# TensorE's queue of an expert-slot stage, written out as 71 slots and as a loop of eight

## The chip, the cores and the metric

One core of a Trainium2 chip runs the kernel. The metric is the device time of one execution in microseconds (us). The engines are TensorE (PE, with its weight loads as PEld), VectorE (DVE), ScalarE (ACT), GpSimd (POOL) and SyncE (SP). Each works through its own list of instructions, in order, and waits for the others by semaphores. A "q" behind an engine's name (PEldq) marks instructions of its sequencer: waits, register operations, branches and DMA issues.

## The reference, cut to what matters

The input is x of 128 x 256 x 128 in float32. Of every block of 128 tokens the 16 with the highest score are kept, so 4096 tokens of 128 values are left. They pass an attention layer (retention with 8 heads) and then a mixture of 8 experts, of which each token uses the two best:

```python
h = top 16 tokens of each block of 128                  # 4096 x 128
h = h + attention(layernorm(h))
xn = layer_norm(layernorm(h))                           # with ln_g, ln_b
top_p, top_i = top_k(softmax(xn @ Wg), 2)
o_e = gelu(xn @ W1[e] + b1[e]) @ W2[e] + b2[e]          # 128 -> 512 -> 128, for 8 experts
out = h + layer_norm(layernorm(h) + sum over the two experts of conf * o_e)
```

The change is in the line of `o_e`.

## The kernel before, in words

The kernel has three stages. First it scores and gathers the tokens. Then the mix stage does the attention and the routing for eight groups of four tiles of 128 tokens. Its schedule `mix_schedule` (L284) writes out steps -2 to 2, runs steps 3 to 5 as a loop on every engine (L288), and writes out the rest. It leaves each token twice in a table `routed` in memory, sorted by expert, each expert's rows padded up to whole tiles of 128.

Then comes the stage of the expert slots. A slot is one tile of 128 rows that belong to one expert. There are SLOTS = 71 slots: 64 tiles' worth of rows and up to 7 more for padding. Which rows a slot takes and which expert it has is known only on the chip. A small table `table` in SBUF holds it: the first row of slot n at n, its expert number at 128 + n. For each slot:

- SP (L351 to L359) reads the slot's row from the table and loads the tile into `xin`, four buffers deep. It runs as a loop of four slots, by `repeat` (L293, the loop itself is L298).
- TensorE turns the tile (`turn_slot`, L1101), a transpose against the identity.
- ScalarE (L570) copies it out as `xT` with the layer norm's scale and shift (L575). Its part runs as a loop of four slots too.
- VectorE (L898) reads the expert number and copies that expert's up weights and bias to `w1_now` (L901).
- TensorE multiplies four times, 128 to 512 (`up`, L1107, matmuls on L1113), into one PSUM bank.
- ScalarE applies bias and gelu in four instructions (L583), each of which counts up the semaphore `s_hid`.
- TensorE multiplies four times, 512 to 128 (`lower`, L1117, matmuls on L1122). The weights `w2_s` stay in SBUF for all experts, so the address holds the expert number, in a register, and register operations on L1122 work it out.
- VectorE adds the bias (L916), and GpSimd scatters the rows to `pairs` (L447), again one instruction stream written out for 71 slots, as VectorE's is.

TensorE's order is written out by hand (L1126 to L1137): in the turn of slot s it turns slot s + 2, loads the expert number of slot s + 1, does the up products of slot s + 1 and then the down products of slot s. The expert number comes by `value_load` (L1099): a load from SBUF into a register (TENSOR_LOAD), a register operation and an assertion of its range. Its waits are: for the tile (`s_xin`), for the turned copies (`s_xTc`, L1104 and L1108), for the copied weights (`s_w1`), for the gelu of two slots before, which frees the bank (`s_hid`, L1111), for the gelu of this slot (`s_hid`, L1118), and for VectorE's read of the result (`s_y`, L1120). A wait may be an instruction of the sequencer (EVENT_SEMAPHORE) or be carried by the next instruction: the first register operation of L1122 carries the one on the gelu.

A matmul of float32 shows as two records of the profile, each with its weight load, so the four products of a slot show as 8 matmuls and 8 weight loads; a transpose shows as one of each.

After the slots the results are loaded back, combined and normed.

Of the kernel before, what the change touches and what calls it, by code (L numbers as in the profile page):

```python
# [28 lines left out]
P = 128  # L29
B, S, D = 128, 256, 128  # L30
# [9 lines left out]
E, HID = 8, 512  # L40
# [4 lines left out]
SLOTS = 2 * TILES + E - 1  # L45
# [45 lines left out]
ds = bass.ds  # L91
# [3 lines left out]
def program(nc, x, tok_w, tok_b, wq, wk, wv, wg, wo, gn_w, gn_b, ffn_wg, w1, b1, w2, b2,  # L95
# [7 lines left out]
    with ExitStack() as ctx:  # L103
        def sb(name, shape, dt=F32):
            return ctx.enter_context(nc.sbuf_tensor(name, shape, dt))

        def ps(name, shape):
            return ctx.enter_context(nc.psum_tensor(name, shape, F32))

        def sem(name):  # L110
            return ctx.enter_context(nc.semaphore(name))
# [4 lines left out]
        ident = cst[:, C_ID:C_ID + P]  # L116
# [10 lines left out]
        w2_s = sb("w2_s", [P, E, HC, D])  # L127
# [71 lines left out]
        table = sb("table", [1, 2 * P], I32)  # L199

        xin = sb("xin", [P, 4, XW])
        dest = sb("dest", [P, 4], U32)
        xT = sb("xT", [P, 2, P])
        w1_now = sb("w1_now", [P, 2, HID + HC])
        hid = sb("hid", [P, 2, HC, P])
# [17 lines left out]
        bank = [ps(f"bank{i}", [P, 512]) for i in range(4)]  # L223
# [30 lines left out]
        s_xin = [sem(f"s_xin{u}") for u in range(4)]  # L254
        s_pairs = [sem(f"s_pairs{u}") for u in range(4)]
        s_dest = sem("s_dest")
        s_xt, s_xTc, s_w1, s_up, s_hid, s_down, s_y = (sem(n) for n in ("s_xt", "s_xTc", "s_w1", "s_up", "s_hid", "s_down", "s_y"))
# [10 lines left out]
        down = [pscore[:, i].rearrange("p a b -> p (a b)") for i in range(2)]  # L268
# [24 lines left out]
        def repeat(eng, step, count, unroll):  # L293

            last = (count - 1) // unroll
            for u in range(unroll):
                step(0, u)
            with eng.Fori(1, last) as i:  # L298
                for u in range(unroll):
                    step(i, u)  # L300
            for u in range(count - last * unroll):
                step(last, u)

        def exists(n, count):

            return not isinstance(n, int) or 0 <= n < count

        def ahead(i, u, by, unroll):

            i, u = i + (u + by) // unroll, (u + by) % unroll  # L310
            return i * unroll + u, i, u
# [150 lines left out]
        def _(act):  # L462
# [123 lines left out]
            def slot(i, u):  # L586
                n, _, v = ahead(i, u, 2, 4)
                if exists(n, SLOTS):
                    xT_out(n, v)
                n, _, v = ahead(i, u, 1, 4)  # L590
                if exists(n, SLOTS):
                    hidden(n, v)
# [364 lines left out]
        def _(pe):  # L957
# [134 lines left out]
            for k in range(2):  # L1092
                last = pe.matmul(ps_c[0:1, k * P:(k + 1) * P], slot_cols[:, k:k + 1], ident, start=True, stop=True)
            last.then_inc(s_tab, 1)
            pe.wait_ge(s_wbig, 16 * (2 * E + 1))
            pe.wait_ge(s_tabT, 1)

            def expert_of(n):
                return pe.value_load(table[0:1, P + n:P + n + 1], min_val=0, max_val=E - 1)  # L1099

            def turn_slot(n):  # L1101
                pe.wait_ge(s_xin[n % 4], 16 * (n // 4 + 1))
                if n >= 2:
                    pe.wait_ge(s_xTc, n - 1)  # L1104
                pe.transpose(bank[n % 2][:, 0:P], xin[:, n % 4, 0:D], ident).then_inc(s_xt, 1)  # L1105

            def up(n):  # L1107
                pe.wait_ge(s_xTc, n + 1)  # L1108
                pe.wait_ge(s_w1, n + 1)
                if n >= 2:  # L1110
                    pe.wait_ge(s_hid, (n - 1) * HC)  # L1111
                for c in range(HC):
                    last = pe.matmul(bank[2 + n % 2][:, c * P:(c + 1) * P], w1_now[:, n % 2, c * P:(c + 1) * P], xT[:, n % 2, :],  # L1113
                                     start=True, stop=True)
                last.then_inc(s_up, 1)

            def lower(n, e):  # L1117
                pe.wait_ge(s_hid, (n + 1) * HC)  # L1118
                if n >= 2:
                    pe.wait_ge(s_y, n - 1)  # L1120
                for c in range(HC):
                    last = pe.matmul(down[n % 2][:, 0:D], hid[:, n % 2, c, :], w2_s[:, ds(e, 1), c, :].rearrange("p a d -> p (a d)"),  # L1122
                                     start=(c == 0), stop=(c == HC - 1))
                last.then_inc(s_down, 1)

            turn_slot(0)  # L1126
            turn_slot(1)
            expert = expert_of(0)
            up(0)
            for s in range(SLOTS):  # L1130
                if s + 2 < SLOTS:
                    turn_slot(s + 2)
                if s + 1 < SLOTS:
                    expert_next = expert_of(s + 1)
                    up(s + 1)
                lower(s, expert)
                expert = expert_next  # L1137

            for g in range(G):
                pe.wait_ge(s_part1, g + 1)  # L1140
# [28 lines left out]
```

## Time and profile before

| | us |
|---|---|
| median of 3 runs | 495.18 |
| lowest and highest | 492.12, 499.52 |
| the profiled execution | 497.09 |
| its span, first to last instruction | 495.2 |

The profiled execution is one run with the hardware profiler on. Its span is 1.9 us shorter than its time; the rest lies around the program. Over the span TensorE is busy 61% of the time, its weight loads 50%, VectorE 58%, ScalarE 49% and GpSimd 49%, and the mean granted clock of TensorE is 0.849 of full speed. These shares are means over the stages: in the expert slots, about 297 to 444 us of the span, they are other than in the stages before and after. Times in the rows below are us from the start of the span, durations us unless ns is said.

### The profile page before, as it was taken

The numbers are of one execution on the slowest core, as the hardware profiler recorded it, in microseconds if no ns is written. First come the engines' busy times: TensorE is split into PE (matmuls) and PEld (weight loads), VectorE is DVE, ScalarE is ACT, GpSimd is POOL, SyncE is SP. The second block draws the span as 40 slices with busy tenths as digits, with TensorE's granted clock in tenths as the row PEclk, the third lists the DMA queues.
The fourth block names the chain that finished last, engine by engine and source line by source line (L and its number), as shares of the span: only waits on it lengthen the run. The fifth ranks groups of instructions, "written<-read, shape, count | busy, mean of one in ns | idle before, by whom it ended". The sixth has DMA issues, their size and how long they took to land.

```text
span 495.2 us, 10150 instructions
## 1 busy us (share of the span) xinstructions
PE 301.8 (61%) x2481; PEld 245.2 (50%) x2481; DVE 285.7 (58%) x1355; ACT 244.5 (49%) x718; POOL 240.2 (49%) x232
## 2 busy tenths in 40 slices
PE   0000056787188867874433109999999999984571
PEld 0000024554166554653422009999999999971110
DVE  0999587885458678777542552333333343332895
ACT  1370032534365565554243107777777777752553
POOL 3434540337814665765777542554545445550332
PEclk9999997988596797977755558999999999995877
DMA  5987397001000100101001121222222222217412
GB/s 240 365 313 305 130 347 218 23 1 54 32 2 2 42 16 27 38 18 34 32 27 43 53 75 45 63 66 64 68 62 66 63 65 66 62 33 239 140 52 81
DMA packets 35257, 45.47 MB, mean 92 GB/s; under 512 B 5594, under 2 KB 29311, under 8 KB 33166
## 3 DMA queue, kind: packets, MB, share of 16 engines
q1 hardware_dynamic: 28224, 33.87, 20.1%
q0 software_dynamic: 5344, 10.53, 6.5%
q10 hardware_dynamic: 1646, 0.55, 0.5%
q8 instruction: 20, 0.33, 0.2%
q14 instruction: 23, 0.19, 0.1%
HBM read 33.82 MB, written 11.57 MB: 92 GB/s over the span
## 4 chain that ended last, share of the span: by engine, by line
PE 32%; DVE 20%; POOL 16%; issue 12%; DMA 8%; ACT 6%; DVEq 4%; SPq 1%; ACTq 0%; POOLq 0%
PE bank L1113 14%; PE pscore L1122 10%; DVE xring L674 7%; POOL hsel L389 6%; POOL routed L397 5%; ACT hid L583 2%; DVE stats L702 2%; DVE prob L735 2%; POOL rstd L377 2%; DMA xring<-x 2%; PE bank L966 2%; DMA routed<-xrow,pos 2%; DMA hsel<-x,index 1%; PE bank L1105 1%; PE pscore L1143 1%
## 5 line engine op out<-in xcount | busy, mean ns | idle before, releaser
L447 POOL DMA_INDIRECT pairs<-yslot,dest x71 | 73.7, 1038 | 81.9 <-DVE dest L911 76.0
L583 ACT ACTIVATE hid<-bank,w_now 128x128 f32<-128x128 f32 x284 | 81.0, 368 | 37.1 <-PE bank L1113 37.1
L1113 PE MATMUL bank<-xT,w_now 128*128 128x128 f32 x568 | 78.8, 283 | 5.2 <-ACT hid L583 4.3
L1122 PE MATMUL pscore<-w_s,hid 128*128 x568 | 75.4, 276 | 0.4 <-ACT hid L583 0.4
L1113 PEld LDWEIGHTS bank<-xT,w_now 128*128 128x128 f32 x568 | 70.6, 196 | 8.5 <-issue 7.7
L397 POOL DMA_INDIRECT routed<-xrow,pos x64 | 62.8, 982 | 22.5 <-issue 17.5
L1122 PEld LDWEIGHTS pscore<-w_s,hid 128*128 128x128 f32 x568 | 69.5, 193 | 0.6 <-issue 0.6
L377 POOL TENSOR_TENSOR rstd<-var,halves 128x4 f32<-128x4 f32 (+1 forms) x24 | 29.7, 1236 | 67.8 <-DVEq L934 30.6
L674 DVE CUSTOM_DVE_ANT_0 xring<-xring,tokw 128x128 f32<-128x128 f32 x208 | 55.3, 330 | 12.0 <-DMA xring<-x 12.0
L901 DVE COPY w_now<-w_s 128x516 f32 x71 | 30.6, 431 | 45.6 <-issue 45.6
L916 DVE TENSOR_TENSOR yslot<-pscore,b_s 128x128 f32<-128x128 f32 x71 | 20.7, 291 | 50.6 <-PE pscore L1122 50.6
L389 POOL DMA_INDIRECT hsel<-x,index x32 | 34.4, 1075 | 22.5 <-DVE index L697 13.5
L735 DVE TENSOR_TENSOR prob<-pscore,cst 128x1024 f32<-128x1024 f32 x32 | 37.6, 1216 | 4.1 <-PE pscore L972 3.9
L575 ACT ACTIVATE xT<-bank,lnb,lng 128x128 f32<-128x128 f32 x71 | 33.1, 466 | 11.7 <-PE bank L1105 11.5
L505 ACT ACTIVATE ln<-hsel,nm,rstd 128x128 f32<-128x128 f32 (+1 forms) x32 | 13.2, 482 | 41.5 <-DVE nm L713 41.5
L966 PE MATMUL bank<-cst,xhat 128*128 128x128 f32 x32 | 8.7, 427 | 35.2 <-ACT xhat L548 35.2
L972 PE MATMUL pscore<-qeo,kT 32*128 32x256 f32 x256 | 22.7, 478 | 11.6 <-DVE prob L735 9.8
L422 POOL TENSOR_TENSOR normw<-normed,gnw 128x512 f32<-128x512 f32 x8 | 10.1, 1267 | 36.7 <-DVE normed L748 36.7
L961 PE MATMUL bank<-cst,spread 128*128 128x16 f32 x4 | 1.0, 322 | 44.2 <-DVE spread L693 44.2
L1105 PE MATMUL bank<-cst,xin 128*128 128x128 f32 x71 | 20.3, 286 | 11.7 <-DMA xin<-routed 11.6
L540 ACT ACTIVATE xrow<-xhat 128x1024 f32<-128x1024 f32 x8 | 8.4, 1056 | 34.4 <-DMA routed<-xrow,pos 34.4
L966 PEld LDWEIGHTS bank<-cst,xhat 128*128 128x128 f32 x32 | 5.5, 210 | 38.6 <-ACT xhat L548 38.6
(170 smaller groups left out, 590.1 us busy)
## 6 DMA issues: line engine op xcount, KB each, us to landing
xring<-x SPq DMA_DIRECT2D x16, 1024.0 KB, 7.3
xin<-routed SPq DMA_DIRECT2D x71, 64.5 KB, 1.8
w_s<-L_ffn_W SPq DMA_DIRECT2D x16, 256.0 KB, 6.5
xring<-pairs SPq DMA_DIRECT2D x8, 512.0 KB, 7.6
out<-prob SPq DMA_DIRECT2D x8, 256.0 KB, 2.3
pairs<-yslot,dest POOLq DMA_INDIRECT x71, 2.3
routed<-xrow,pos POOLq DMA_INDIRECT x64, 2.3
cst<-consts SPq DMA_DIRECT2D x1, 712.0 KB, 12.7
```

What stands on the lines that cost most here:

```text
L377: return nc.gpsimd.tensor_tensor(dst, base, halves[:, 0:base.shape[1]], ALU.pow)
L389: nc.gpsimd.indirect_dma_start(out=hsel[:, t, :], out_offset=None, in_=x_tokens, in_offset=bass.IndirectOffsetOnAxis(ap=index[:, t:t + 1], ...
L397: nc.gpsimd.indirect_dma_start(out=routed, out_offset=bass.IndirectOffsetOnAxis(ap=pos[:, n:n + 1], axis=0), in_=xrow[:, choice, t, :], in ...
L447: nc.gpsimd.indirect_dma_start(out=pairs, out_offset=bass.IndirectOffsetOnAxis(ap=dest[:, u:u + 1], axis=0), in_=yslot[:, u, :], in_offset ...
L575: nc.scalar.activation(xT[:, u % 2, :], bank[u % 2][:, 0:P], ACT.Identity, scale=lng[:, 0:1], bias=lnb[:, 0:1]).then_inc(s_xTc, 1)
L583: nc.scalar.activation(hid[:, u % 2, c, :], bank[2 + u % 2][:, c * P:(c + 1) * P], ACT.Gelu_apprx_tanh, bias=w1_now[:, u % 2, HID + c:HID ...
L674: last = nc.vector.tensor_tensor_reduce(out=row, in0=row, in1=tokw[:, :], scale=1.0, scalar=0.0, op0=ALU.mult, op1=ALU.add, accum_out=scor ...
L735: nc.vector.tensor_tensor(prob[:, t, :, :].rearrange("p (j i) n -> p j (i n)", i=2), pscore[:, :, t % 2, :], decay, ALU.mult).then_inc(s_p ...
L901: nc.vector.tensor_copy(w1_now[:, n % 2, :], w1_s[:, ds(e, 1), :].rearrange("p a b -> p (a b)")).then_inc(s_w1, 1)
L1105: pe.transpose(bank[n % 2][:, 0:P], xin[:, n % 4, 0:D], ident).then_inc(s_xt, 1)
L1113: last = pe.matmul(bank[2 + n % 2][:, c * P:(c + 1) * P], w1_now[:, n % 2, c * P:(c + 1) * P], xT[:, n % 2, :], start=True, stop=True)
L1122: last = pe.matmul(down[n % 2][:, 0:D], hid[:, n % 2, c, :], w2_s[:, ds(e, 1), c, :].rearrange("p a d -> p (a d)"), start=(c == 0), stop=( ...
```

## The change

TensorE's part of the slots is no longer written out 71 times. It goes through `repeat` (L293) with 8 slots as the body: the first 8 slots are written out, then a loop `Fori(1, 8)` runs seven times over 8 slots, and the last 7 are written out. In the loop the number of the slot is a register's value, so the waits and the address of the expert number in the table are worked out from it. The expert number of the first slot of each body is loaded at the body's head; that of each following slot is loaded in the slot before it, behind `turn_slot` and ahead of `up`, as before. The last slot of a body loads none. The queues of the other engines keep their code. `exists` (L304) is true for a register value; `ahead` (L308) gives the number, the turn of the loop and the place in the body of the slot that is `by` further on.

```diff
+            UNROLL = 8
+
             def expert_of(n):
-                return pe.value_load(table[0:1, P + n:P + n + 1], min_val=0, max_val=E - 1)
-
-            def turn_slot(n):
-                pe.wait_ge(s_xin[n % 4], 16 * (n // 4 + 1))
-                if n >= 2:
+                return pe.value_load(table[0:1, ds(n + P, 1)], min_val=0, max_val=E - 1)
+
+            def turn_slot(n, i, u):
+                pe.wait_ge(s_xin[u % 4], (i * 2 + u // 4 + 1) * 16)
+                if exists(n - 2, SLOTS):
                     pe.wait_ge(s_xTc, n - 1)
-                pe.transpose(bank[n % 2][:, 0:P], xin[:, n % 4, 0:D], ident).then_inc(s_xt, 1)
-
-            def up(n):
+                pe.transpose(bank[u % 2][:, 0:P], xin[:, u % 4, 0:D], ident).then_inc(s_xt, 1)
+
+            def up(n, u):
                 pe.wait_ge(s_xTc, n + 1)
                 pe.wait_ge(s_w1, n + 1)
-                if n >= 2:
+                if exists(n - 2, SLOTS):
                     pe.wait_ge(s_hid, (n - 1) * HC)
...
-            def lower(n, e):
+            def lower(n, u, e):
                 pe.wait_ge(s_hid, (n + 1) * HC)
-                if n >= 2:
+                if exists(n - 2, SLOTS):
                     pe.wait_ge(s_y, n - 1)
...
-            turn_slot(0)
-            turn_slot(1)
-            expert = expert_of(0)
-            up(0)
-            for s in range(SLOTS):
-                if s + 2 < SLOTS:
-                    turn_slot(s + 2)
-                if s + 1 < SLOTS:
-                    expert_next = expert_of(s + 1)
-                    up(s + 1)
-                lower(s, expert)
-                expert = expert_next
+            turn_slot(0, 0, 0)
+            turn_slot(1, 0, 1)
+            up(0, 0)
+            expert = None
+
+            def slot(i, u):
+                nonlocal expert
+                s = i * UNROLL + u
+                if u == 0:
+                    expert = expert_of(s)
+                n, ni, v = ahead(i, u, 2, UNROLL)
+                if exists(n, SLOTS):
+                    turn_slot(n, ni, v)
+                n, ni, v = ahead(i, u, 1, UNROLL)
+                following = expert_of(s + 1) if u < UNROLL - 1 else None
+                if exists(n, SLOTS):
+                    up(n, v)
+                lower(s, u, expert)
+                expert = following
+
+            repeat(pe, slot, SLOTS, UNROLL)
```

## Rows read from the trace of the kernel before

**Rows 1.** Windows: stretch, busy us (count) by engine, clock, DMA share, GB/s.

```profile
428.00:440.00 12.00, 11.58 (x103) 11.37 (x102) 4.58 (x18) 8.93 (x30) 6.36 (x6) 1.00 0.19 54
```

**Rows 2.** Waits of 296 to 450 us: who waited for what, total us, times, longest.

```profile
PEld bank L1113 <- issue: 7.7, 14, 0.8
PE bank L1113 <- ACT hid L583: 4.3, 11, 0.4
```

**Rows 3.** Timeline from 320 us: start, us, engine, line, operation.

```profile
320.14 0.97 PEld L1113 LDWEIGHTS bank<-xT,w_now 128*128 128x128 f32 x8
...
321.34 1.14 ACT L583 ACTIVATE hid<-bank,w_now 128x128 f32<-128x128 f32 x4 [0.36 <-PE bank L1113]
...
322.03 0.97 PEld L1113 LDWEIGHTS bank<-xT,w_now 128*128 128x128 f32 x8
...
323.93 0.97 PEld L1113 LDWEIGHTS bank<-xT,w_now 128*128 128x128 f32 x8
```

**Rows 4.** Timeline, the next two starts of up products.

```profile
325.91 0.19 PEld L1113 LDWEIGHTS bank<-xT,w_now 128*128 128x128 f32 x1
...
328.58 0.52 PEld L1113 LDWEIGHTS bank<-xT,w_now 128*128 128x128 f32 x4 [0.58 <-issue]
```

**Rows 5.** Chain that ended last: first and last of ten paused starts.

```profile
328.61 1.13 PE bank L1113 x8
...
435.04 1.13 PE bank L1113 x8
```

**Rows 6.** DMA queues of 296 to 450 us: packets, MB, share.

```profile
q8 instruction: 12, 0.20, 0.5%
```

**Rows 7.** Sequencer lines in an ordinary slot: durations ns, first and last start.

```profile
L1122 PEldq FUSED_REGOPS  x4: 46/46/46, 322.5 to 322.9; - x4
...
L1104 PEldq EVENT_SEMAPHORE  x1: 51/51/51, 323.0 to 323.0; - x1
...
L1099 PEldq TENSOR_LOAD <-table x1: 302/302/302, 323.2 to 323.2; - x1
...
L1111 PEldq EVENT_SEMAPHORE  x1: 51/51/51, 323.8 to 323.8; - x1
```

**Rows 8.** The same lines in the slot with the pause.

```profile
L1104 PEldq EVENT_SEMAPHORE  x1: 51/51/51, 326.9 to 326.9; - x1
...
L1099 PEldq TENSOR_LOAD <-table x1: 301/301/301, 327.9 to 327.9; - x1
```

**Rows 9.** Windows: one turn of the mix loop (PE, PEld, DVE, ACT, POOL).

```profile
147.00:168.70 21.70, 18.32 (x164) 14.37 (x156) 15.90 (x67) 12.22 (x26) 12.20 (x13) 0.69 0.07 22
```

**Rows 10.** DMA queues of 147 to 190 us, the instruction packets.

```profile
q14 instruction: 2, 0.02, 0.1%
```

**Rows 11.** Line L288, the mix loop's branch: all turns, then TensorE's first.

```profile
L288 PEldq COMPARE_BRANCH  x3: 76/213/234, 147.0 to 189.1; - x3
...
L288 PEldq ALU_OP  x1: 32/32/32, 146.9 to 146.9; - x1
L288 PEldq COMPARE_BRANCH  x1: 234/234/234, 147.0 to 147.0; - x1
L288 PEldq FUSED_REGOPS  x1: 41/41/41, 147.3 to 147.3; - x1
```

**Rows 12.** Register operations of ScalarE's and SP's slot loops.

```profile
L572 ACTq ALU_OP  x32: 35/35/35, 309.2 to 436.2; - x32
L572 ACTq FUSED_REGOPS  x16: 46/46/52, 311.1 to 433.7; - x16
...
L574 ACTq ALU_OP  x32: 35/35/35, 308.3 to 434.7; - x32
...
L579 ACTq ALU_OP  x16: 35/35/35, 308.4 to 430.9; - x16
...
L353 SPq FUSED_REGOPS  x10: 51/152/159, 319.9 to 329.5; - x10
```

**Rows 13.** DMA queues of 325 to 326 us.

```profile
q8 instruction: 1, 0.02, 5.8%
```

More of the change, by code:

```diff
@@ L1104, in turn_slot @@
                     pe.wait_ge(s_xTc, n - 1)
-                pe.transpose(bank[n % 2][:, 0:P], xin[:, n % 4, 0:D], ident).then_inc(s_xt, 1)
-            def up(n):
+                pe.transpose(bank[u % 2][:, 0:P], xin[:, u % 4, 0:D], ident).then_inc(s_xt, 1)
+            def up(n, u):
                 pe.wait_ge(s_xTc, n + 1)
                 pe.wait_ge(s_w1, n + 1)
-                if n >= 2:
+                if exists(n - 2, SLOTS):
                     pe.wait_ge(s_hid, (n - 1) * HC)
                 for c in range(HC):
-                    last = pe.matmul(bank[2 + n % 2][:, c * P:(c + 1) * P], w1_now[:, n % 2, c * P:(c + 1) * P], xT[:, n % 2, :],
+                    last = pe.matmul(bank[2 + u % 2][:, c * P:(c + 1) * P], w1_now[:, u % 2, c * P:(c + 1) * P], xT[:, u % 2, :],
@@ L1114, in up @@
                                      start=True, stop=True)
                 last.then_inc(s_up, 1)
-            def lower(n, e):
+            def lower(n, u, e):
                 pe.wait_ge(s_hid, (n + 1) * HC)
-                if n >= 2:
+                if exists(n - 2, SLOTS):
                     pe.wait_ge(s_y, n - 1)
                 for c in range(HC):
-                    last = pe.matmul(down[n % 2][:, 0:D], hid[:, n % 2, c, :], w2_s[:, ds(e, 1), c, :].rearrange("p a d -> p (a d)"),
+                    last = pe.matmul(down[u % 2][:, 0:D], hid[:, u % 2, c, :], w2_s[:, ds(e, 1), c, :].rearrange("p a d -> p (a d)"),
```

## The prediction

> **What bounds the kernel now.** I read the windows of 12 us first. In the expert slots (about 297 to 444 us) TensorE is busy 11.58 of 12 us at a granted clock of 1.00, VectorE 4.58, ScalarE 8.93, GpSimd 6.36 [rows 1]. The stage is as long as TensorE's queue takes for 71 slots, so anything that delays TensorE there lengthens the kernel. Nothing ahead of the stage is touched by the change, and what stands behind it (the final norm) starts when the last slot is done.
>
> Then the waits: in the stage TensorE idles ahead of L1113, 14 times by "issue" for 7.7 us, and 4.3 us put down to ScalarE [rows 2]. "Issue" means that no semaphore held it: its own sequencer came late. The timeline shows the pattern. Ordinary slots start their up products (L1113) every 1.895 us: 320.14, 322.03, 323.93 [rows 3]. Then one starts at 325.91 (1.98) and the next at 328.58 (2.67) [rows 4]. The pauses come every fifth or sixth slot; from the one at 328.61 to the one at 435.04 are 106.43 us, 52 slots (52 x 1.895 = 98.5) and nine further pauses [rows 5], so (106.4 - 98.5) / 9 = 0.88 us for each.
>
> What the pause is: the stage has 12 packets of 16.4 KB on an instruction queue [rows 6], and as many pauses. A slot is 44 instructions on TensorE's queue (8 weight loads and 8 matmuls for each product, 4 register operations, 2 for the transpose, 3 for the expert number, 3 waits); 71 x 44 / 12 = 260 for a packet. So straight code is fetched in blocks of about 256 instructions, and each block costs 0.88 us. In the slot of the pause the load of the expert number (L1099) starts 1.0 us after the wait L1104, in an ordinary slot 0.1 to 0.2 [rows 7, 8].
>
> **A second limit close behind the first.** This decides the case. The sequencer works in order, and the register operation ahead of the down products (L1122) carries the wait for the gelu. Follow one loop: up products start 320.14, gelu starts 321.34 (+1.20) and takes 1.14, to 322.48 [rows 3]; the register operation starts at 322.5; then come the down products, L1104 at 323.0, the load of the number at 323.2, the wait L1111 at 323.8 (0.05 long) [rows 7], and the up products two slots on start at 323.93 [rows 3]. The loop is 1.20 + 1.14 + about 1.42 = 3.76 us and two slots of matmuls are 3.79: a room of 0.03 us. The pause agrees: a load some 0.85 us late [rows 7, 8] makes an up product 0.77 us late (2.67 - 1.90) [rows 4]. So work added to the sequencer between L1122 and L1113 is not hidden by the matmuls; it lengthens every second slot by nearly its own length.
>
> **The change part by part.** Let "lap" be a turn of the loop, 8 slots. 71 slots become 8 straight, 7 laps, 7 straight.
>
> 1. Fetches. Old code is 71 x 44 = 3124 instructions; new is 8 x 44, one body of some 8 x 48, and 7 x 44, about 1045: 4.1 blocks instead of 12.2. If the laps fetch nothing, 8.1 pauses x 0.88 = **-7.1 us**. That a lap can repeat without fetching is seen in the mix loop: 164 + 156 matmuls and weight loads from branch to branch, more than a block of 256 [rows 9], and during its two repeats (147 to 190 us) the only instruction packets are two on queue 14, none on TensorE's queue 8 [rows 10]. The new body is about 390, somewhat longer.
>
> 2. Backward branch. TensorE's in the mix loop: ALU operation at 146.9, branch at 147.0 lasting 234 ns, register operation at 147.3, so about 0.49 us up to the step's own work [rows 11]. It stands between lower(7) and the next up: in the loop of waits, 0.49.
>
> 3. Expert number. The number of a lap's first slot is loaded at its head and the second's just behind: two loads in slot 0, none in slot 7. A load with its register operation and assertion takes from 323.2 to 323.8, 0.65 us [rows 7]. In slot 7 the saving buys nothing, since TensorE's 1.895 is then the bound and the next wait for the gelu takes back the lead; in slot 0 it costs 0.65 in full. The load is still ahead of the up products, so its own wait is not new.
>
> 4. Register values. Wait values and the table's address were constants and are now computed. The bounds from rows: ScalarE's loop has four such waits a slot and 32 + 16 + 32 + 16 = 96 register operations in 64 slots, 1.5 a slot, so equal values are computed once [rows 12]; SP computes its table address with one of 51 ns [rows 12]. On TensorE one costs about 0.1 us with what lies around it (ALU at 146.9, branch at 147.0) [rows 11]. Below: 0, if all fit where the sequencer waits anyhow. Above: 4 waits and an address in the stretch, each computed anew, 0.5 us. I take two a slot there (address, one new slot value) = 0.2, as rows 12 are nearest; the waits on the input slots add 0.1 in three slots of a lap, and slot 0, where nothing is known yet, some 0.3 more with its address. The four-fold values for the gelu's semaphore are first needed ahead of the wait for it and lie under it.
>
> Sum for a lap: the stretches of slots 2, 4, 6 and 0 lie on one loop of waits: 4 x (0.2 - 0.03) + 0.3 + 0.3 = 1.28; branch 0.49; second load 0.65. Together **2.42 us**, x 7 = 16.9, and the doubled load once more where straight code enters the loop, 0.7: **+17.6 us**. With -7.1: **+10.5 us**. Against the profiled execution (495.2 span, 497.1 us) that is 507.6; that execution is 1.9 above the median of 495.2, so the forecast is **505.7 us**.
> Ends: with 0.05 for the slot's registers and nothing else added, 0.08 + 1.14 = 1.2 a lap, 8.5 + 0.7 - 7.1 = +2.1 (497). With 0.5: 4 x 0.47 + 0.3 + 1.14 = 3.3 a lap, 23.2 + 0.7 - 7.1 = +16.8 (512).
>
> Other engines: they keep their code. VectorE is idle for 7.4 of 12 us and GpSimd for 5.6, and ScalarE's 3.1 idle us are waits for TensorE [rows 1]. Nothing of theirs is moved.
>
> The Trainium skill has a price for the branch: "Advanced Engine Details and Errata", Control Flow Timing, gives about 108 ns for compare-and-branch. The trace has 213 and 234 ns for the two taken ones on TensorE [rows 11]; by the page the sum would be 7 x 0.12 = 0.8 us lower. The measured one is used.
>
> **Rivals.**
> *A, laps fetch again.* A body of 390 instructions spans two or three blocks, the mix body two; nothing seen shows that three stay. If a taken branch finds its block gone, the lap waits for at least one fetch. In straight code the packet of the pause lies between 325 and 326 us [rows 13] and the load that was held starts at 327.9 [rows 8], some 2.1 us from the one to the other; a lap that needs the block at once has all of that as a pause: 7 x 2.1 = 15 us for one block a lap. 505.7 + 15 = **521**, more with two. For: the body is longer than any that the trace repeats. Against: the mix loop's two repeats without a packet [rows 9, 10].
> By the Trainium skill ("Runtime: NRT & Kernel Launch", Instruction fetch mechanics) a taken branch whose target lies outside a window of two pages of 16 KB forces a fetch before work goes on. The mix loop, inside two pages, agrees; no row shows a body across three.
>
> *B, the other side.* The fetch pauses go and the lap's additions stay small: branch and second load partly run while matmuls already queued are worked off, and register operations fall under the wait for the gelu. If a lap costs under 1.0 us (7.1 / 7), the kernel is not slower; at a lap cost of zero it is 495.2 - 7.1 = **488**. For: TensorE's queue lets the sequencer run ahead. Against: the loop of waits with its room of 0.03.
>
> *C, the pauses are not the fetches'.* They come by position in the slot sequence, at the load of the number, for a reason that a loop keeps. Then -7.1 is not earned: 495.2 + 17.6 = **513**. For: the delayed instruction is that load [rows 8], not one at the edge of a block. Against: 12 packets [rows 6] for 12 pauses.
>
> **How the numbers follow.** Main case 0.72 (its own range 497 to 512), A 0.12, B 0.10, C 0.06. A measurement of this kernel tells about 2% from no change, 9.9 us, and the forecast of +10.5 is just beyond. Of the main case a little over half is above 505.1: 0.38; with A and C 0.56 slower. Faster by over 2% needs under 485.3, beyond even B: 0.03. Within: 0.41. Range: from 497, which leaves most of B out, to 520, which leaves A out.
>
> **What would show it.** Packets on queue 8 in the slot stage: 4 or 5 instead of 12, none in the middle laps. No pause at every sixth slot. One pause of about 1.7 to 2 us per lap at its first slot, put down to "issue". Ordinary slots at 1.97 to 2.0 us on average over two instead of 1.895, again with ScalarE's gelu and the sequencer in the chain and TensorE's own busy time unchanged. Slot 7 at 1.895. Clock still 1.00. I am wrong if ordinary slots of a lap stay at 1.895 (then the registers are hidden), if there are packets in each lap (A), or if pauses keep their six-slot step (C).

## The result, and the profile after

| | before | after |
|---|---|---|
| median of 6 runs, us | 495.5 | 505.93 |
| lowest and highest | 492.12, 503.08 | 503.99, 507.18 |
| profiled execution | 497.09 | 505.35 |
| its span | 495.2 | 502.4 |

The ratio is 1.0233 (95% interval 1.0189 to 1.0278): the loop makes the kernel slower, by about 2%. Every ratio here leaves out executions that took over 1.5% longer than the fastest of the same kernel, while the medians take in all. In the two profiles all of the difference arose in the expert slots. The up products' weight loads reach from 296.9 to 441.4 us before and from 296.6 to 449.0 after, 144.5 and 152.4 us, so +7.9; the span grew by 7.2. I call this length "the stage" below. It holds 70 steps from slot to slot, 132.7 us at 1.895 us each, and 0.8 us of the last slot's loads: 133.5 us would be the stage without a pause. The line of the up products is L1115 now, of the down products L1124.

The timeline of the changed kernel, weight loads, one lap (start us, length, line):

```profile
348.28 0.97 PEld L1115 LDWEIGHTS bank<-xT,w_now 128*128 128x128 f32 x8
...
350.62 0.14 PEld L1107 LDWEIGHTS bank<-cst,xin 128*128 128x128 f32 x1 [0.48 <-issue]
351.73 0.97 PEld L1115 LDWEIGHTS bank<-xT,w_now 128*128 128x128 f32 x8 [0.96 <-issue]
...
353.62 0.97 PEld L1115 LDWEIGHTS bank<-xT,w_now 128*128 128x128 f32 x8
...
355.78 0.97 PEld L1115 LDWEIGHTS bank<-xT,w_now 128*128 128x128 f32 x8 [0.23 <-issue]
...
357.67 0.97 PEld L1115 LDWEIGHTS bank<-xT,w_now 128*128 128x128 f32 x8
...
359.71 0.97 PEld L1115 LDWEIGHTS bank<-xT,w_now 128*128 128x128 f32 x8
...
361.62 0.97 PEld L1115 LDWEIGHTS bank<-xT,w_now 128*128 128x128 f32 x8
...
363.78 0.97 PEld L1115 LDWEIGHTS bank<-xT,w_now 128*128 128x128 f32 x8 [0.23 <-issue]
...
365.67 0.41 PEld L1115 LDWEIGHTS bank<-xT,w_now 128*128 128x128 f32 x3
```

Read the steps from start to start: 3.45, 1.89, 2.16, 1.89, 2.04, 1.91, 2.16, 1.89. Before they were 1.895 and now and then a pause [rows 3, 4]. The first step has the lap's head in it (+1.56), and every second one after it is 0.15 to 0.27 longer, which adds 0.7. This lap is 17.4 us, 2.2 more than 8 x 1.895.

The sequencer at the lap's head (line, operation, durations ns, first and last start us):

```profile
L1124 PEldq FUSED_REGOPS  x4: 46/46/46, 348.8 to 349.2; - x4
...
L298 PEldq ALU_OP  x1: 36/36/36, 349.3 to 349.3; - x1
L298 PEldq COMPARE_BRANCH  x1: 207/207/207, 349.4 to 349.4; - x1
L298 PEldq FUSED_REGOPS  x1: 68/68/68, 349.7 to 349.7; - x1
...
L1101 PEldq TENSOR_LOAD <-table x2: 298/302/306, 349.8 to 350.8; - x2
...
L1113 PEldq ALU_OP  x1: 36/36/36, 351.6 to 351.6; - x1
```

The gelu releases L1124 at 348.8. Then everything is one chain without a wait: 0.5 us of down products, branch and what goes with it from 349.3 to 349.8, two loads that start at 349.8 and 350.8, register operations up to 351.6, and the up products at 351.73. That is 2.9 us from the release to the up products; in an ordinary slot of before the same way took 1.4, from 322.5 to 323.93 [rows 3, 7].

Three views: the waits of the stage, its instruction packets, and the only instruction packets of the later laps (330 to 436 us):

```profile
PEld bank L1115 <- issue: 11.2, 24, 1.0
```

```profile
q8 instruction: 4, 0.07, 0.2%
```

```profile
q14 instruction: 6, 0.05, 0.2%
```

"Issue" ahead of the up products: 24 times for 11.2 us, where it was 14 for 7.7 [rows 2]. Packets on TensorE's instruction queue (q8): 4 in the stage, where there were 12 [rows 6], and none in the later laps.

### The profile page after: what moved, and what is told of

It is laid out like the page before. It is cut to its first block, busy times and chain, and to the rows that moved or that the text cites. A ratio compares the mean times of both kernels' runs of the same rounds, so it can differ in the third digit from the quotient of the medians.

```text
span 502.4 us, 10372 instructions
## 1 busy us (share of the span) xinstructions
PE 305.5 (61%) x2481; PEld 245.5 (49%) x2482; DVE 285.5 (57%) x1355; ACT 244.6 (49%) x718; POOL 240.1 (48%) x232
## 4 chain that ended last, share of the span: by engine, by line
PE 35%; DVE 20%; POOL 15%; issue 12%; DMA 7%; ACT 5%; DVEq 4%; SPq 1%; ACTq 0%; POOLq 0%
PE bank L1115 14%; PE pscore L1124 12%; DVE xring L674 7%; POOL hsel L389 6%; POOL routed L397 5%; DVE stats L702 2%; DVE prob L735 2%; POOL rstd L377 2%; DMA xring<-x 2%; PE bank L966 2%; DMA routed<-xrow,pos 2%; PE bank L1107 2%; DMA hsel<-x,index 2%; PE pscore L1154 1%; DMA xin<-routed 1%
## 5 line engine op out<-in xcount | busy, mean ns | idle before, releaser
L1115 PE MATMUL bank<-xT,w_now 128*128 128x128 f32 x568 | 79.4, 284 | 6.6 <-ACT xT L575 5.4
L1115 PEld LDWEIGHTS bank<-xT,w_now 128*128 128x128 f32 x568 | 70.6, 195 | 12.2 <-issue 11.2
L1124 PE MATMUL pscore<-w_s,hid 128*128 x568 | 75.6, 276 | 0.4 <-ACT hid L583 0.4
L1124 PEld LDWEIGHTS pscore<-w_s,hid 128*128 128x128 f32 x568 | 69.7, 193 | 0.6 <-issue 0.6
```

The costliest lines, as they stand in the source:

```text
L1115: last = pe.matmul(bank[2 + u % 2][:, c * P:(c + 1) * P], w1_now[:, u % 2, c * P:(c + 1) * P], xT[:, u % 2, :], start=True, stop=True)
L1124: last = pe.matmul(down[u % 2][:, 0:D], hid[:, u % 2, c, :], w2_s[:, ds(e, 1), c, :].rearrange("p a d -> p (a d)"), start=(c == 0), stop=( ...
```

## The experiments

Stages and times of all versions; where a ratio is given it is against runs of the kernel before on the same chip. The two versions with "one_number" leave out the loads of the expert numbers and don't compute the reference.

| version | median us | ratio (95%) | stage us |
|---|---|---|---|
| before | 495.5 | | 144.5 |
| after, loop of 8 | 505.93 | 1.0233 (1.0189 to 1.0278) | 152.4 |
| control (before again) | 497.09 | 0.9897 (0.9779 to 1.0015) | 145.0 |
| control_b, control_c (one each) | 504.17, 502.81 | | 150.7, 147.9 |
| straight_two_loads | 518.05 | 1.0533 (1.0463 to 1.0602) | 164.0 |
| straight_behind_up | 491.12 | 0.9992 (0.9953 to 1.0031) | 135.8 |
| straight_behind_again | 491.73 | 0.9922 (0.9885 to 0.9959) | 137.8 |
| loop_behind_up | 496.78 | 1.0057 (1.0009 to 1.0104) | 142.5 |
| loop_first_behind | 505.59 | 1.0284 (1.0224 to 1.0343) | 151.4 |
| loop_4 | 517.57 | 1.0411 (1.0313 to 1.0509) | 163.0 |
| loop_16 | 503.05 | 1.0108 (1.0013 to 1.0204) | 148.1 |
| straight_one_number | 489.86 | 0.9868 (0.9775 to 0.9960) | 135.1 |
| loop_one_number | 489.06 | 0.9917 (0.9882 to 0.9951) | 135.3 |

### Is the sequencer's stretch a limit? A second load in straight code

```diff
+                    expert_of(s + 1)
                     expert_next = expert_of(s + 1)
```

> The kernel before (71 slots written out), with the expert number loaded twice ahead of each slot's up products; the second load's register is used. Theory (a loop of waits through TensorE's sequencer: gelu wait, down products, load, up products; 3.76 us against 3.79 us for two slots of matmuls): 0.65 us more in that stretch makes two slots 4.41 us, so a slot 2.20 instead of 1.895, 70 x 0.31 = +21.7, and one block of instructions more: about 518 us. Rival 1 (TensorE's queue runs ahead and hides sequencer work): 496 us, slots still 1.895. Rival 2 (each load costs its own length in each slot): 70 x 0.65 = +45, 541 us.

Measured 518.05, a ratio of 1.0533. Weight loads of the up products, from its timeline:

```profile
401.58 0.97 PEld L1113 LDWEIGHTS bank<-xT,w_now 128*128 128x128 f32 x8 [0.32 <-issue]
403.75 0.97 PEld L1113 LDWEIGHTS bank<-xT,w_now 128*128 128x128 f32 x8 [0.24 <-issue]
```

2.17 us from one to the next. Most steps lie between 2.16 and 2.4; some ten, up to 3.3, have a pause in them. Both rivals are out: the queue doesn't hide a load, and a load costs half its length in each slot, since the loop of waits spans two. The stage grew by 19.5 us where 21.7 and one pause were expected.

### Where the loads stand: behind the up products, straight and looped

```diff
-            expert = expert_of(0)
...
                 if s + 1 < SLOTS:
-                    expert_next = expert_of(s + 1)
                     up(s + 1)
-                lower(s, expert)
-                expert = expert_next
+                lower(s, expert_of(s))
```

> The kernel before, but each slot's own number is loaded behind the up products of the next slot, just ahead of the down products that use it: the same 71 loads, none between the wait for the gelu and the up products. Theory: ordinary slots stay at 1.895 (matmuls were the bound), the stretch has 0.65 us more room, so a load that comes 0.86 late at a fetched block shows as 0.2 instead of 0.8 us: 12 x 0.6 = -7 us, about 488. Rival 1 (the fetch itself stops the queue, whatever stands there): pauses of 0.8 stay, 495. Rival 2 (the load now delays the down products each slot, as their address needs it): up to 0.3 a slot, +20, 515.

Measured 491.12. Timeline of straight_behind_up, first around one packet of queue 8 (it starts at 326.2), then around the only one with a pause:

```profile
325.91 0.97 PEld L1113 LDWEIGHTS bank<-xT,w_now 128*128 128x128 f32 x8
327.81 0.97 PEld L1113 LDWEIGHTS bank<-xT,w_now 128*128 128x128 f32 x8
```

```profile
358.42 0.97 PEld L1113 LDWEIGHTS bank<-xT,w_now 128*128 128x128 f32 x8
...
360.85 0.14 PEld L1105 LDWEIGHTS bank<-cst,xin 128*128 128x128 f32 x1 [0.57 <-DMA xin<-routed]
360.92 0.97 PEld L1113 LDWEIGHTS bank<-xT,w_now 128*128 128x128 f32 x8
```

The code is fetched as before (12 packets on queue 8 in the stage), and but for the start of the stage there is one pause, of 0.6 us. The stage is 8.7 us shorter than in the profile of before. The ratio, 0.9992, didn't say so, and so it ran again:

> The version with the loads behind the up products once more, with more rounds, as its ratio (0.999 with runs of before between 490 and 504 us) and its stage in the trace (135.1 against 143.7 us) don't agree. By the stage: 487 to 492 us and a ratio of 0.98 to 0.99. If the pauses that it removes are absent in a part of the executions of before: a ratio between 0.99 and 1.00.

The ratio is 0.9922 here, with an interval just below 1, while that of the first series has 1 in it: the gain lies between nothing and 1%, half or less of what the stages differ by. The profile of this second series also differs from the first. Its stage is 137.8 us, and behind several of its 12 packets a step is 2.1 to 2.4 us long. The section on the hardware comes back to both.

The same order in the loop of eight, where `expert_of(s)` is called in `lower`'s place of each slot and none at the lap's head:

```diff
-                if u == 0:
-                    expert = expert_of(s)
...
-                following = expert_of(s + 1) if u < UNROLL - 1 else None
...
-                lower(s, u, expert)
-                expert = following
+                lower(s, u, expert_of(s))
```

> The changed kernel (loop of eight), but each slot's own number is loaded behind the next slot's up products, just ahead of its down products; one load in every slot, none doubled. Theory: the stretch from the gelu wait to the up products loses 0.65 + 0.1 and gains nothing, so register operations (0.3) and branch (0.49) fit into the room of 0.75 + 0.03 nearly: laps of 15.2 to 15.6 us instead of 17.4, 7 x 1.9 = -13 and no doubled load at the entry and the tail, -1.5: about 491 us, beating both kernels. Rival 1 (the sequencer's total work of a slot, some 1.8 us, is the limit and its order doesn't matter): laps of 16 to 17, 500 us or more. Rival 2 (the branch itself stalls TensorE): a pause of 1 us or more stays at each lap's head, 498.

Measured 496.78, so my 491 was wrong and the first rival partly right. Its timeline, where the up products and the down products of a lap's later slots are seen:

```profile
370.81 0.97 PEld L1115 LDWEIGHTS bank<-xT,w_now 128*128 128x128 f32 x8
...
380.41 0.97 PEld L1115 LDWEIGHTS bank<-xT,w_now 128*128 128x128 f32 x8
381.45 0.97 PEld L1124 LDWEIGHTS pscore<-w_s,hid 128*128 128x128 f32 x8
382.45 0.14 PEld L1107 LDWEIGHTS bank<-cst,xin 128*128 128x128 f32 x1
382.77 0.97 PEld L1115 LDWEIGHTS bank<-xT,w_now 128*128 128x128 f32 x8 [0.18 <-ACT hid L583]
...
386.79 0.97 PEld L1115 LDWEIGHTS bank<-xT,w_now 128*128 128x128 f32 x8
```

Eight slots from 370.81 to 386.79 take 15.98 us, 0.8 more than matmuls need, and the down products come 1.04 behind the up products where 0.89 is their work. From 380.2 to 384.5, over the lap's head, the sequencer's own rows follow one another with no gap over 0.12 us. So there are now two limits in one lap: the loop of waits, eased, and the plain sum of the sequencer's work. The second had not been in my account.

> The changed kernel, but the number of a lap's first slot is loaded behind the up products of the second instead of at the lap's head; the other seven are loaded as they were. Theory in detail: the pause at the lap's head shrinks by 0.65 to 0.75 (from 3.45 to some 2.75 between two starts), but the sequencer has the same work up to the next up products, which then come late by about as much; only 0.1 to 0.4 a lap is left, -1 to -3 us in all: 503 to 505 us. Rival (the prediction's simple sum, each load in the stretch costs 0.65 and each outside nothing): 7 x 0.75 + 0.7 = -6, 500 us.

Its edit moves the head's load behind the second slot's up products:

```diff
-                if u == 0:
-                    expert = expert_of(s)
...
                     up(n, v)
+                if u == 0:
+                    expert = expert_of(s)
```

Measured 505.59, stage 151.4 against 152.4. Timeline at a lap's head:

```profile
368.53 0.97 PEld L1115 LDWEIGHTS bank<-xT,w_now 128*128 128x128 f32 x8
371.18 0.97 PEld L1115 LDWEIGHTS bank<-xT,w_now 128*128 128x128 f32 x8 [0.72 <-ACT hid L583]
373.86 0.30 PEld L1115 LDWEIGHTS bank<-xT,w_now 128*128 128x128 f32 x2 [0.45 <-issue]
```

The head's step falls from 3.45 to 2.65, as a simple sum has it, and the next rises from 1.89 to 2.68. The sequencer's rows of both slots, from 369.0 to 373.8, again follow one another with no gap over 0.12 us: no gelu is waited for there, and where in that work the load stands makes little difference.

### Does a lap fetch, and what does its head cost? Bodies of 4 and 16

```diff
-            UNROLL = 8
+            UNROLL = 16
...
-                pe.wait_ge(s_xin[u % 4], (i * 2 + u // 4 + 1) * 16)
+                pe.wait_ge(s_xin[u % 4], (i * 4 + u // 4 + 1) * 16)
```

> The changed kernel with 16 slots as the body: 16 straight, 3 laps, 7 straight; 39 slots of code, some 1850 instructions, the body about 770 or three whole blocks and a part. Theory (what a lap costs: 1.5 us at its head, about 0.1 a slot for the registers; fetches only on the first pass): 3 x (1.5 + 1.5) + 0.9 at the tail = +9.9, fetches 6 or 7 instead of 12, each 0.9: -5; about 500 us. Rival (a body of more than two blocks has to be fetched in every lap): 2 or more packets a lap, each with a wait of some 2 us at the branch or behind it: 3 x 4 = +12 more, 512, and packets in the second and third lap.

Measured 503.05, 3 us above the forecast. Seven packets on queue 8 in the stage; of 368 to 442 us, the second and third lap, the DMA queues list these and no other instruction packet:

```profile
q14 instruction: 3, 0.02, 0.1%
```

Three laps, with two branches back, of a body of some 16 x 48 instructions, about three blocks of 256, and nothing of it fetched in the second and third lap. Rival A of the prediction is out for this body, at 16.4 KB a packet [rows 6] an estimated 48 KB. By the Trainium skill ("Advanced Engine Details and Errata", ISA Cache) TensorE keeps 128 KB of instructions in lines of 16 KB; the trace agrees as far as this body goes. By the Trainium skill ("Runtime: NRT & Kernel Launch", Instruction fetch mechanics) a branch back out of a window of two pages forces a fetch. That would have cost packets here, and there are none; the measurement decides for this loop.

> The changed kernel with 4 slots as the body: 4 straight, 16 laps, 3 straight. Theory: 16 times 1.5 us at the lap's head and some 0.3 for the registers of the other slots (two steps of the loop of waits), 16 x 1.8 = +29, and one pause of 0.8 at the tail; two fetches instead of 12, -8.5: 495 + 21 = 516 us. Rival 1 (registers are most of the cost, by the slot, and the head of a lap little): same as with eight, 506. Rival 2 (branch and doubled load in full, 1.24 each, nothing else): 16 x 1.24 - 8.5 = +11, 506.

Its edit is the same with 4 in place of 16, and `i * 1` in the wait. Measured 517.57. Timeline, up products of one lap of four:

```profile
401.33 0.97 PEld L1115 LDWEIGHTS bank<-xT,w_now 128*128 128x128 f32 x8
404.73 0.97 PEld L1115 LDWEIGHTS bank<-xT,w_now 128*128 128x128 f32 x8 [0.94 <-issue]
406.62 0.97 PEld L1115 LDWEIGHTS bank<-xT,w_now 128*128 128x128 f32 x8
408.76 0.97 PEld L1115 LDWEIGHTS bank<-xT,w_now 128*128 128x128 f32 x8 [0.21 <-issue]
410.65 0.97 PEld L1115 LDWEIGHTS bank<-xT,w_now 128*128 128x128 f32 x8
```

Steps of 3.40, 1.89, 2.14, 1.89: 9.32 us where four slots need 7.58. The head costs 1.50, the registers of the other slots 0.25, and 16 laps of 1.74 are 27.8 us. The forecast of 1.8 a lap holds, and both rivals, at 506, are out.

### Is it the loads? One number for all slots, straight and looped

In both, slot 0's number is loaded once and used for all 71 slots' down products, so 70 loads are left out and the output is another. More is gone than the loads: with one number for all, the address of the down weights is worked out once. Before it had 284 register operations in the stage, four a slot, which take 0.5 us of the stretch [rows 7]; straight_one_number has

```profile
L1122 PEldq FUSED_REGOPS  x4: 46/48/51, 302.7 to 303.2; - x4
```

and the looped one has four as well. So 0.65 and 0.5 of about 1.4 us are out of the stretch. In the loop the branch and the register operations of the waits stay.

```diff
                 if s + 1 < SLOTS:
-                    expert_next = expert_of(s + 1)
                     up(s + 1)
                 lower(s, expert)
-                expert = expert_next
```

> The kernel before with one load of an expert number (slot 0's) used for the down products of all 71 slots, so 70 loads are left out and the down products use expert 0's weights. 41 instructions a slot: 11 or 12 fetched blocks. Theory (the pause is a load held up by the fetch that is under way): with no load there is no pause, slots 1.895 all through, the stage 135 us long: 487 us, like the version with the loads behind the up products. Rival (crossing into a new block holds any instruction): pauses of 0.1 to 0.8 us stay, every sixth slot.

> The changed kernel (loop of eight) with slot 0's number for the down products of all 71 slots: no load in the loop, 70 of 71 are left out, expert 0's down weights are used everywhere. Branch and register operations stay. Theory (what costs time is the sum of the sequencer's work, and half of it is the load): the sequencer needs about 1.1 us a slot and 0.5 more at a lap's head, all of it under 1.895 us of matmuls, and the stretch behind the gelu wait is 0.75 shorter; laps of 15.2 us without a pause, the stage 135 us as in the straight version with one number, 487 to 491 us. Rival 1 (a taken branch itself holds up TensorE, empties its queue or the like): a pause of 0.3 us or more at each lap's head, 2 to 5 us. Rival 2 (wait values in registers are slow in themselves): slots stay near 2.1.

489.86 and 489.06, with stages of 135.1 and 135.3. The looped one's timeline around a lap's head, whose branch starts at 376.3:

```profile
371.85 0.97 PEld L1115 LDWEIGHTS bank<-xT,w_now 128*128 128x128 f32 x8
373.74 0.97 PEld L1115 LDWEIGHTS bank<-xT,w_now 128*128 128x128 f32 x8
375.66 0.97 PEld L1115 LDWEIGHTS bank<-xT,w_now 128*128 128x128 f32 x8
377.56 0.97 PEld L1115 LDWEIGHTS bank<-xT,w_now 128*128 128x128 f32 x8
```

The branch and the register operations of the waits cost nothing once loads and address operations are gone; straight_one_number with its 11 packets has no pauses either, but for the start of the stage. So these parts of the change have no price of their own. The price is that of whatever is added to a sequencer with 0.03 us left in that stretch, and nearly half of what fills it is the load. How much of the relief is the load's and how much the address's these two runs can't tell; straight_two_loads and loop_behind_up, which add or move loads alone, show that the load's share is real.

### The kernel before, again

> The kernel before, unchanged, for a second profile of it: its executions on this chip reach from 490 to 504 us while those of the version with the loads behind the up products lie within 489 and 492 but for one. Theory: ratio 1.00; the stage is 143 to 144 us from the first to the last up products again and the spread comes from stages that no edit touches (then the span of this profile differs from 495.2 elsewhere). Rival: the pauses at fetched blocks vary from one execution to the next, and the stage does too, by 3 us or more.

> The kernel before, unchanged, a third profile. Its executions lie partly at 490 to 492 and partly at 497 to 504 us. Theory A (the pauses at fetched blocks are shorter in some executions): a profile of 490 to 492 us has a stage of 138 us or less between the first and the last up products, one of 497 to 504 has 143 or more. Theory B (other stages vary): the stage has 143 to 144 us in either.

> The same once more: by theory A the stage's length goes with the total, by theory B it is 143 to 144 us whatever the total is.

The first had a span of 497.9 and a stage of 145.0: of the 2.7 us that its span is longer than that of before, only 0.5 lie in the stage. The other two, one execution each, had spans of 502.3 and 500.9 and stages of 150.7 and 147.9. So the stage has 6.2 of 7.1 us more in the one and 3.4 of 5.7 in the other. Timeline of control_b:

```profile
338.00 0.97 PEld L1113 LDWEIGHTS bank<-xT,w_now 128*128 128x128 f32 x8
340.00 0.97 PEld L1113 LDWEIGHTS bank<-xT,w_now 128*128 128x128 f32 x8
343.40 0.97 PEld L1113 LDWEIGHTS bank<-xT,w_now 128*128 128x128 f32 x8 [0.57 <-issue]
```

The pause is 3.40 - 1.895 = 1.5 us, where it was 0.8 [rows 4]. Theory A, that the pauses are longer, holds for most of what these two long executions have more; 0.9 and 2.3 us of it lie in other stages. None of 490 to 492 us was caught with a profile, so its short side is open.

## Why the prediction came out as it did

The forecast was 505.7 us, the measured median 505.93. What costs time in a lap was forecast rightly. Two terms of the sum were off, in opposite directions, and the account of how a fetch makes a pause was wrong, so the agreement to 0.2 us is luck.

- The room of 0.03 us in the loop of waits: it was read from rows that give the sequencer's starts to a tenth of a microsecond, so the rows alone didn't carry it. straight_two_loads bears it out: two of its ordinary steps, 2 x 2.2, less the 0.65 of the load are 3.75 us, where two slots of matmuls are 3.79.
- The lap: forecast +2.42, and +2.2 in the lap shown. Of it the head (slot 0: branch 0.49, load 0.65, its registers 0.5 to 0.6) was forecast at 1.6 to 1.7 and is 1.56, and slots 2, 4 and 6 together at 0.7 to 0.8 and are 0.27 + 0.15 + 0.27 = 0.7. The seven laps reach from 313.22 to 435.23, 122.0 us against 56 x 1.895 = 106.1: +15.9 instead of +16.9.
- The doubled load where the body is entered or left: forecast 0.7; at the tail it is 437.98 - 435.23 - 1.895 = 0.85 in the timeline after.
- The fetches: this term was mis-sized. Forecast -7.1, for 8.1 packets fewer at 0.88. The count was right (4 for 12). But the stage of before lies 11.0 us above its 133.5, and that of after 18.9, of which 15.9 and 0.85 are the laps' and the tail's; so 11.0 fell to about 2.2 and the gain was 8.8. More than half of the 2.2 is the long second step at the start of the stage, which every version has (3.0 to 3.6 us, 3.0 in straight_one_number). The step that failed is that a packet has a price of its own: of the 4 that are left, one, near 441.5 in the tail, has a pause like the old ones, 0.8 us, and the two in the body's first pass next to none. The section on the hardware has the reason.
- Sum in the traces: +15.9 + 0.85 - 8.8 = +7.9 in the stage, against +10.5 forecast. The medians differ by 10.4. The profiled execution of before was 1.6 above its median and that of after 0.6 below; where in the program the other executions differ no profile shows.
- Rival A (laps fetch again) is refuted: no packet of queue 8 in the later laps here or in loop_16. B (hidden) is refuted by laps that cost 2.2 where it had under 1.0. C, that the pauses come at the load for a reason that a loop keeps, is out too: in the later laps the loads stand at the same place, and without packets those pauses are gone. But its doubt about the fetch was sound. TensorE doesn't wait for its instructions there; it waits for a tile.

## What to carry to other kernels

Before an engine's written-out queue is turned into a loop, follow its sequencer once around: from the wait that holds it to the first instruction that the engine needs next, and compare with the engine's own work for the same time. If both are equal within a few hundredths of a microsecond, as here, each branch and register operation is paid; if there is room, as in loop_one_number, a loop is free. A first thing to try is to take a register load (0.65 us with its range check) out of that stretch: straight_behind_up, the fastest version that computes the reference, does that with the order of two lines, for a gain of at most 1%. In the loop the same order, which also needs no doubled load, took 505.9 us down to 496.8. And where a pause is put down to "issue", look at the waits that the next instructions carry before the fetch is blamed.

## What the runs showed of the hardware that was not expected

A packet of instructions that is fetched while a tile load is on its way delays the tile. The tile loads of `xin` are issued by SP on L357 and take 1.8 us to land. These two views of before show the one whose tile is turned in the slot of the pause [rows 4, 8, 13], and the next:

```profile
L357 SPq DMA_DIRECT2D xin<-routed x1: 341/341/341, 324.8 to 324.8; - x1
DMA to landing us min/median/max: 3.0/3.0/3.0
```

```profile
L357 SPq DMA_DIRECT2D xin<-routed x1: 337/337/337, 326.7 to 326.7; - x1
DMA to landing us min/median/max: 1.8/1.8/1.8
```

It took 1.2 us longer and landed at 327.8: fifteen of its sixteen pieces were there by 326.6, the last at 327.82. On TensorE's list the turn of that tile (L1105) stands between the wait L1104 and the load of the number. It starts as the tile lands, and the load starts with it [rows 8]:

```profile
327.86 0.14 PEld L1105 LDWEIGHTS bank<-cst,xin 128*128 128x128 f32 x1
```

So what holds the sequencer is the wait for the tile. At 11 of the 12 packets of before the held load starts 0.04 us after the last piece of its tile; at the twelfth that piece isn't in the trace. In control_b the packet between 339 and 341 us is longer, 1.47 us against 0.93, and so is the tile load:

```profile
L357 SPq DMA_DIRECT2D xin<-routed x1: 338/338/338, 338.9 to 338.9; - x1
DMA to landing us min/median/max: 3.8/3.8/3.8
```

It lands at 342.7, and the load of the number starts there, 1.8 us after the wait L1104 ahead of it, which was issued at 340.9. The pause is 1.5 us instead of 0.8.

```profile
L1099 PEldq TENSOR_LOAD <-table x1: 296/296/296, 342.7 to 342.7; - x1
```

The load of the number has no part in being held. In straight_behind_again the wait L1111 stands behind the turn in its place, and it is held in the same way, from 319.8 to 320.8, where an ordinary one follows L1104 after 0.1:

```profile
L1104 PEldq EVENT_SEMAPHORE  x1: 51/51/51, 319.7 to 319.7; - x1
L1111 PEldq EVENT_SEMAPHORE  x1: 51/51/51, 320.8 to 320.8; - x1
```

The tiles there take 2.5 to 3.4 us at all 12 packets, yet no step grows by more than 0.5 us: that is the room which the moved load left. straight_behind_up had luck on top: all but one of its packets started just before a tile load's issue or 1.3 us and more behind it, and the tiles on their way then took 1.8 to 2.0 us; the one that started 1.0 us behind made its tile take 3.3, and there is the pause at 360.9. In straight_behind_again they started 0.2 to 1.3 us behind. In the later laps of after, without packets, no tile took over 2.4; the slowest one far from any packet, in control, took 2.7. Of the packets that after has left, the one in the tail made its tile take 3.0 us and shows as a pause. The one at 313.3 delayed a tile too, but at the lap's head the sequencer comes to the turn later and waits only some 0.4 us for it. That the packet delays the tile is read from this coincidence; by what way it does is open.

The times of the written-out kernel scatter from 490 to 508 us, while twelve executions of loop_one_number lie between 486.24 and 490.05. That packets meet tile loads at one time and miss them at another would fit this, and the small ratios of straight_behind_up too: if some executions of before have short pauses, there is less to win. This last step is argued and not shown. A tile load that is issued earlier would take the pauses away as well; no run tried it.
